# Rows kept on chip between the two row stages of each block, and the last rows joined with the feed-forward

**Profiler page.** One profiled execution on the slowest core, in us unless ns is written; L12 is line 12 of the kernel. 1 busy time (PEld: TensorE's weight loads), 2 busy tenths in 40 slices (PEclk: granted clock), 3 DMA queues, 4 the chain that ended last, 5 costly groups with the idle time before them and its releaser, 6 DMA issues. The chain is left out here.

```text
span 3167.0 us, 38923 instructions
## 1 busy us (share of the span) xinstructions
PE 2596.0 (82%) x13585; PEld 2216.3 (70%) x13585; DVE 1887.2 (60%) x3559; ACT 1357.7 (43%) x2706; POOL 1145.4 (36%) x886
## 2 busy tenths in 40 slices
PE   3999999538573499988989988899888899864999
PEld 3777777328463387876878866778767789653997
DVE  2888888633843536765457755367654577615862
ACT  1556555401343235644346643356543466412431
POOL 2888888774613003231012221032310122322420
PEclk9999999759686699999999998999989999885999
DMA  7434443129377311012111022120122110323101
GB/s 242 83 80 76 76 76 73 11 60 287 81 240 221 95 54 44 17 56 91 62 50 48 15 83 93 35 65 17 50 87 73 49 34 16 95 85 84 51 21 33
DMA packets 183064, 246.03 MB, mean 78 GB/s; under 512 B 110269, under 2 KB 118904, under 8 KB 175443
## 3 DMA queue, kind: packets, MB, share of 16 engines
q1 hardware_dynamic: 91312, 196.19, 21.0%
q0 software_dynamic: 91552, 47.27, 7.4%
HBM read 189.90 MB, written 52.95 MB: 77 GB/s over the span
## 5 line engine op out<-in xcount | busy, mean ns | idle before, releaser
L2106 POOL TENSOR_SCALAR prob<-prob,rden,linked 125x1250 f32<-125x1250 f32 x160 | 224.1, 1401 | 946.8 <-DVE rden L2073 946.8
L579 POOL DMA_INDIRECT pairs<-late_cnt,late_idx x160 | 359.8, 2249 | 105.8 <-DMA pairs<-late_cnt,late_idx 53.3
L2024 ACT CAST prob_high<-ps 125x375 fp32r<-125x375 f32 (+1 forms) x480 | 231.3, 504 | 266.5 <-PE ps L1986 266.2
L2065 DVE CUSTOM_DVE_ANT_0 prob<-ps,mask 125x1250 f32<-125x1250 f32 x160 | 233.1, 1457 | 127.1 <-PE ps L1962 114.6
L2078 DVE TENSOR_TENSOR prob_low<-ps,prob_high 125x375 fp32r<-125x375 f32 (+1 forms) x480 | 270.2, 586 | 46.7 <-ACT prob_high L2024 46.7
L538 PE MATMUL ps<-onehot,mhi 125*128 125x512 f32 (+1 forms) x960 | 252.8, 373 | 20.7 <-DVE onehot L426 20.6
L1975 PE MATMUL ps<-ident,prob 125*125 125x125 f32 x1600 | 252.2, 273 | 17.4 <-POOL prob L2106 10.7
L338 POOL DMA_INDIRECT Hg<-h_rows,dsti x160 | 224.8, 1405 | 102.9 <-issue 98.5
L1975 PEld LDWEIGHTS ps<-ident,prob 125*125 125x125 f32 x1600 | 232.4, 187 | 29.8 <-POOL prob L2106 22.9
L538 PE MATMUL ps<-onehot,mlo 125*128 125x512 f32 (+1 forms) x960 | 244.3, 363 | 0.0
L2016 ACT ACTIVATE prob<-prob,top 125x1250 f32<-125x1250 f32 x160 | 214.6, 1341 | 44.2 <-DVE top L2065 36.2
(11 more groups left out here) (405 smaller groups left out, 6130.0 us busy)
## 6 DMA issues: line engine op xcount, KB each, us to landing
mask<-mask_d SPq DMA_DIRECT2D x40, 546.9 KB
g_row<-g_d SPq DMA_DIRECT2D x80, 250.0 KB
g_d<-g_row SPq DMA_DIRECT2D x70, 250.0 KB
sg_wd<-L_ffn_Wd SPq DMA_DIRECT2D x32, 512.0 KB, 6.7
w_ring<-L_ffn_Wd SPq DMA_DIRECT2D x16, 1024.0 KB, 7.5
w_ring<-L_ffn_Wu SPq DMA_DIRECT2D x16, 1024.0 KB, 11.2
pairs<-zeros POOLq DMA_DIRECT2D x18, 625.0 KB, 25.2
keyrow<-keys_d SPq DMA_DIRECT2D x40, 244.1 KB
```

The costliest lines, as they stand in the source:

```text
L579: nc.gpsimd.indirect_dma_start(pairs[a][:, :], bass.IndirectOffsetOnAxis(T.E.late_idx[:, c:c + 1], 0), T.E.late_cnt[:, c:c + 1], None, com ...
L2024: s.copy(M.pt[0][:, n % 3, 0:w], T.ps[0:P, 3 + n % 4, 0:w]).then_inc(high, 1)
L2065: v.tensor_tensor_reduce(M.prob[:, r, :], S(u)[0:P, 0:N], M.mask[:, it % MASKS, :], 1.0, 3.0e38, ALU.add, ALU.min, M.top[:, r:r + 1]).then ...
L2106: nc.gpsimd.tensor_scalar(M.prob[:, r, :], M.prob[:, r, :], M.rden[:, r:r + 1], T.linked[:, it:it + 1], ALU.mult, ALU.mult).then_inc(norme ...
```

**Starting point.**

| what | us |
|---|---|
| three timed runs, median | 3167.38 (3164.61 to 3171.53) |
| profiled execution, its own time / its span | 3168.78 / 3167.0 |
| stage "attn to mlp" of one block, first load to last unit | 2696.6 to about 2792 |
| its first to last adds of rows (L1811), last block | 2704.1 to 2757.5, ten tiles |
| stage "mlp to qkv" of one block, first to last adds of rows (L1811) | 2352 to 2407.9, ten tiles |
| stage "mlp to final" with the join after it | about 2792 to 2864 |
| feed-forward, from its first load to its first unit of products (L2366) | 2863.8 to 2907.8 |
| TensorE, one tile of a 512-wide product of three passes (L1475, twelve matmuls) | 3.3 |
| TensorE, the two condition matmuls and the transposes of a tile (L1637, L690) | 1.2 |
| TensorE, one unit (L1466), 500 columns | 3.3 |
| rounding a 128x512 piece on ScalarE (L1698) / its low part on VectorE (L1802) | 0.61 / 0.68 |
| low part of 128x500 on GpSimd (L1590), alone; bias of a tile on GpSimd (L1603) | 1.2; 1.3 |
| VectorE's low part of the condition weights (L1852), beside a busy GpSimd / alone | 2.19 / 1.22 |

**Computes.**

```python
for i in range(4):                      # graph network, 4 heads of 128
    y = cond_layer_norm(x, cond, s1_w[i], s1_b[i], b1_w[i], b1_b[i])
    y = sparse_attention(y, src, dst, wq[i], bq[i], wk[i], bk[i], wv[i], bv[i], wo[i], bo[i])
    x = x + y
    y = cond_layer_norm(x, cond, s2_w[i], s2_b[i], b2_w[i], b2_b[i])
    y = relu(y @ m_w1[i] + m_b1[i]) @ m_w2[i] + m_b2[i]
    x = x + y
...
x = x + graph_net(layernorm(x), ...)
# feed-forward, hidden size 1408, weights quantised to -s, 0, s in groups of 128
x = x + (silu(y @ gate.T) * (y @ up.T)) @ down.T    # y = layernorm(x)
```

**Modification.** Ten tiles `kept` take the place of the ring of four: "attn to mlp" loads each tile once in two transfers (112 and 13 rows), "mlp to qkv" finds them on chip and only stores them. The bias of the second product is added by GpSimd (`carry`) in "attn to mlp", after a tile has been centred; in the last block `carry` also adds the tile of `x_d`. GpSimd takes the subtraction that makes the low part of the first weights (`split`) from VectorE. The stage "mlp to final" is gone; its product is made at the start of the feed-forward's stage, tile by tile with the norm and the transposes, while the first weights are quantised. The first rounding of `h` there is issued before the last unit's gating is done.

```diff
@@ -1508,6 +1507,9 @@
...
+        kept = [47712 + 2048 * t for t in range(6)] + [105056 + 2048 * t for t in range(4)]
+        self.kept = [at(f"kept_{t}", off, [P, D]) for t, off in enumerate(kept)]
+        self.x = at("x_row", 32032, [P, 3, D])
...
@@ -1550,35 +1553,27 @@
             @block.sync
             def _(sp):
                 def load(t):
-                    if t >= 4:
-                        if norm:
-                            sp.wait_ge(centered, t - 3)
-                        sp.wait_ge(gst[t % 4], 16 * (t // 4))
-                    sp.dma_start(g(t), g_d[t * P:(t + 1) * P, :]).then_inc(g_in[t % 4], 16)
-                    if sink == "final":
-                        if t >= 2:
-                            sp.wait_ge(biased, t - 1)
-                        sp.dma_start(M.y[:, t % 2, :], x_d[t * P:(t + 1) * P, :]).then_inc(x_in[t % 2], 16)
-                ahead = 2 if sink == "final" else 4
-                if pe_source:
+                    wide(sp, g(t), g_d[t * P:(t + 1) * P, :], g_in[t])
+                if source == "attn":
                     load(0)
                     load(1)
-                if norm:
-                    loads(sp, cw_in, b_in, w_in)
-                if pe_source:
-                    for t in range(2, ahead):
+                loads(sp, cw_in, b_in, w_in, bias_in)
+                if source == "attn":
+                    for t in range(2, NT):
                         load(t)
+                if last:
+                    for t in range(NT):
+                        if t >= 3:
+                            sp.wait_ge(summed, 2 * (t - 2))
+                        wide(sp, M.x[:, t % 3, :], x_d[t * P:(t + 1) * P, :], x_in[t % 3])
+                if source == "mlp":
                     for t in range(NT):
                         sp.wait_ge(added, t + 1)
-                        sp.dma_start((g_d if norm else x_d)[t * P:(t + 1) * P, :], g(t)).then_inc(gst[t % 4], 16)
-                        if t + ahead < NT:
-                            load(t + ahead)
-                if norm:
-                    late(sp, cw_ready, cw_next, made, a_in, unit_made, v_in)
-                if pe_source:
-                    for t in range(NT - 4, NT):
-                        sp.wait_ge(gst[t % 4], 16 * (t // 4 + 1))
-                else:
+                        wide(sp, g_d[t * P:(t + 1) * P, :], g(t), stored)
+                late(sp, cw_ready, cw_next, made, a_in, unit_made, v_in)
+                if source == "mlp":
+                    sp.wait_ge(stored, 32 * NT)
+                elif source == "first":
                     sp.wait_ge(T.spilled, 64)
...
@@ -1589,22 +1584,40 @@
...
+                def carry(t):
+                    pool.wait_ge(centered, t + 1)
+                    if last:
+                        pool.wait_ge(x_in[t % 3], 32 * (t // 3 + 1))
+                        nc.gpsimd.tensor_tensor(g(t), g(t), M.x[:, t % 3, :], ALU.add).then_inc(summed, 1)
+                        pool.wait_ge(summed, 2 * t + 1)
+                    if t == 0:
+                        pool.wait_ge(bias_in, 16)
+                    nc.gpsimd.tensor_tensor(g(t), g(t), bvo[:, 2, :], ALU.add).then_inc(summed, 1)
+
+                def split(k):
+                    pool.wait_ge(b_high, k + 1)
+                    nc.gpsimd.tensor_tensor(M.b[1][:, k, :], M.raw_b[:, k, :], M.b[0][:, k, :].bitcast(F32),
+                                            ALU.subtract).then_inc(b_cut, 1)
+                if source == "attn":
+                    o_lo(0)
                     for t in range(NT):
-                        if source == "attn" and t + 1 < NT:
+                        if t + 1 < NT:
                             o_lo(t + 1)
-                        pool.wait_ge(g_in[t % 4], 16 * (t // 4 + 1))
-                        if sink == "final":
-                            pool.wait_ge(x_in[t % 2], 16 * (t // 2 + 1))
-                            nc.gpsimd.tensor_tensor(g(t), g(t), M.y[:, t % 2, :], ALU.add).then_inc(spare, 1)
-                            pool.wait_ge(spare, t + 1)
+                        pool.wait_ge(g_in[t], 32)
                         nc.gpsimd.tensor_tensor(g(t), g(t), bias, ALU.add).then_inc(biased, 1)
+                        if 2 <= t < KD + 2:
+                            split(t - 2)
+                        if t >= 6:
+                            carry(t - 6)
+                    for t in range(NT - 6, NT):
+                        carry(t)
+                else:
+                    for k in range(KD):
+                        split(k)
 
             @block.tensor
             def _(pe):
-                order = units() if norm else []
+                order = units()
 
                 def src(t):
                     if t >= 2:
...
@@ -1842,6 +1840,8 @@
                         v.tensor_tensor(M.h[1][:, f, n0:n0 + nn], M.hs[:, n % 2, 0:nn], M.h[0][:, f, n0:n0 + nn].bitcast(F32),
                                         ALU.subtract).then_inc(h_cut, 1)
                     elif m == 1:
+                        if source == "mlp":
+                            dve.wait_ge(stored, 32 * NT)
                         dve.wait_ge(h_high, n - 12 + 2)
...
@@ -1861,8 +1861,6 @@
                         finish(t - 8)
                     if t >= 3:
                         low(t - 3)
-                    if 3 <= t < KD + 3:
-                        split(M.raw_b, M.b, b_high, b_cut, -DH ** -0.5 if three else 1.0, [t - 3])
                 scales(NT - 1)
                 modulate(NT - 2)
...
@@ -2145,13 +2143,13 @@
             return loads, late
 
         def mlp_loads(L, last):
-            def loads(sp, cw_in, b_in, w_in):
+            def loads(sp, cw_in, b_in, w_in, bias_in):
                 sp.dma_start(flat(M.raw_b), one(par("m_w1", L))).then_inc(w_in, 16)
                 sp.dma_start(bqk[:, 3, :], one(par("m_b1", L))).then_inc(b_in, 16)
+                sp.dma_start(bvo[:, 2, :], bro("m_b2", L)).then_inc(bias_in, 16)
...
@@ -2164,14 +2162,14 @@
                 sp.dma_start(flat(M.raw_a), one(par("wo", L))).then_inc(rest_in, 16)
                 sp.dma_start(bvo[:, 1, :], bro("bo", L)).then_inc(rest_in, 16)
             attention(nc, T, M, mask_d, rest, 32)
-            rows_stage(nc, T, M, "attn", "mlp", g_d, x_d, *mlp_loads(L, last), bvo[:, 1, :], bqk, bvo)
+            rows_stage(nc, T, M, "attn", "mlp", g_d, x_d, *mlp_loads(L, last), bvo[:, 1, :], bqk, bvo, last=last)
 
         rows_stage(nc, T, M, "first", "qkv", g_d, x_d, *qkv_loads(0, True), None, bqk, bvo)
         with nc.Fori(0, 3) as L:
             attend(L, False)
-            rows_stage(nc, T, M, "mlp", "qkv", g_d, x_d, *qkv_loads(L + 1, False), bvo[:, 2, :], bqk, bvo)
+            rows_stage(nc, T, M, "mlp", "qkv", g_d, x_d, *qkv_loads(L + 1, False), None, bqk, bvo)
         attend(3, True)
-        rows_stage(nc, T, M, "mlp", "final", g_d, x_d, None, None, bvo[:, 2, :], bqk, bvo)
+    return M
 
...
                     v.tensor_tensor(g, g, T.ps[:, 2 * (u % 2) + 1, 0:nn], ALU.mult).then_inc(inner, 1)
 
-                def center(t):
-                    if t >= 3:
-                        dve.wait_ge(turned, t - 2)
-                    v.tensor_scalar(y[:, t % 3, :], T.X[:, t, :], T.mv[:, t, 0:1], T.rstd[:, t:t + 1],
-                                    ALU.subtract, ALU.mult).then_inc(row, 1)
+                def sum_rows(t):
+                    dve.wait_ge(src_made, t + 1)
+                    v.tensor_tensor(X(t), T.ps[0:P, source_bank(t), :], X(t), ALU.add).then_inc(summed, 1)
+                    dve.wait_ge(summed, t + 1)
+                    do(v.bn_stats(T.stats[:, t, :], X(t)))
+                    v.bn_aggr(T.mv[:, t, :], T.stats[:, t, :]).then_inc(row, 1)
+
+                def scales(t):
+                    dve.wait_ge(std_s, t + 1)
+                    do(v.reciprocal(T.rstd[:, t:t + 1], T.std[:, t:t + 1]))
+                    v.scalar_tensor_tensor(shift[:, t:t + 1], T.mv[:, t, 0:1], -1.0, T.rstd[:, t:t + 1],
+                                           ALU.mult, ALU.mult).then_inc(scale_s, 1)
...
@@ -2302,24 +2316,25 @@
...
-                choose(0)
-                dve.wait_ge(x_in, 32)
-                norm_rows(nc, T.X, T.stats, T.mv, chain)
-                chain.settle()
-                dve.sem_inc(stats_s, 1)
-                dve.wait_ge(std_s, 1)
-                do(v.reciprocal(T.rstd[:], T.std[:]))
-                for t in range(NT + 1):
-                    if t < NT:
-                        center(t)
+                    v.tensor_tensor(X(t), T.ps[0:P, 4 + t % 4, :], X(t), ALU.add).then_inc(added, 1)
+
+                for t in range(NT):
+                    sum_rows(t)
                     if t >= 1:
-                        low_y(t - 1)
-                dve.wait_ge(turned, NT)
-                low_w(0)
+                        scales(t - 1)
+                    if t == 1:
+                        measure(0)
+                    if t in (2, 3):
```

(138 more changed lines are left out.)

28 lines of the change are left out of this document (8 added, 20 removed).

**Outcome.** The edit saved 4.9% of the run time.

The kernel takes 3014.6 us (median of four runs, 3007.9 to 3022.8) where the kernel before takes 3166.3: the ratio is 0.9514, with a 95% interval of 0.9498 to 0.9529. It is 152 us faster. The profiled execution after has a span of 3021.0 us, 146 us less than the 3167.0 before; it was the slowest of the four, which is why the spans differ by less than the medians.

What follows compares the result with a forecast made beforehand. The prediction held that adds waiting for GpSimd's bias, and that for the load of old rows, set the pace, not TensorE, which also idled around the end stage. 3167 less 37, 65 and plus 9 is 3074 us, between 3052 and 3100.

Steps and rivals of the forecast that it cites:

- attn to mlp: Stage run four times: GpSimd's split delays its next o_low and bias, 2 us lost each time, 8 to 10 in all.
- mlp to qkv: Stage run three times: with rows on chip some five tiles go at TensorE's 4.5 us, 12 us gained each, 37 in all.
- The join: Last unit to first of the feed-forward: end stage merged in, about 54 us in place of 116, 62 us gained.
- The overlap at the end of the kernel: End of the kernel: overlap there gives 3 us more, beside the 62.
- The cycle: Tiles 2 to 5 of "attn to mlp": ScalarE's rounding, then GpSimd's split, o_low and bias, 7.1 us a tile against 5.9.
- sign of a slower kernel: All four "attn to mlp" stages: GpSimd-ScalarE cycle over 12 us for most tiles, VectorE slowed, giving 3200 us; chance of slower 0.03.

**Why the prediction was wrong.**

**The main cause.** In the kernel before, rows travelled in transfers of 125 rows, and the sync engine's queue waited for each store to land, 7.3 us on average, before it issued the next load. That wait, not TensorE, set 7.4 us a tile. Cutting each transfer in 112 + 13 rows and changing nothing else took the kernel from 3173.2 to 3040.9 us; keeping the rows on chip and joining the stages, with transfers of 125 rows, took it to 3018.9; the change, which does both, to 3014.6 beside 3166.3. So most of the gain is this wait taken off the path. By stretches of the traces, the width alone gave 24 us from the last unit of the graph network to the first of the feed-forward, 45 in "mlp to qkv" and what follows it, and 63 in "attn to mlp"; the change gave 78, 58 and 12. The join thus adds 54 us that the width does not give, and "attn to mlp" gives back 51, because there the split on GpSimd takes the place of the wait. No run keeps the rows without joining the stages, so these two are told apart by the stretches alone.

**The steps that failed.** The prediction added up three terms, 37 us less, 62 less and 9 more; they measured 58.5 less, 78.3 less and 12.1 less, so it was 59 us too careful. In the first two the mechanism was right and the size was off; in the third the sign was wrong. It named the wait of the adds as one for the load of the old rows, and did not look at what the load itself waited for. For the first two terms that did no harm, since the change removes both waits, but it could not have told that the width of the transfers alone would do most of the work, nor that "attn to mlp" stood to gain as much as it did.

**"mlp to qkv": forecast 37 us less in three blocks, measured 58.5.** The mechanism was right, and the term was mis-sized. The pace with the rows on chip was taken as 3.3 us for the product of a tile and 1.2 us for condition and transposes, 4.5 us, and 7.9 us with a unit of the next product, so that the last tiles would gain nothing. The 3.3 us were the durations of three trace rows added up, and these overlap. The starts stand 2.86 us apart with the instruction behind them, the tiles 3.7 us, and with a unit 6.4 us. The trace before could have shown it: its last two tiles, each with a unit, already stood 7.4 and 7.2 us apart, less than the 7.9 us given to TensorE. From the first to the last tile the stage took 36.7 us instead of 54 to 55; some 5 us more were gained in what follows it in the three blocks.

**The join: forecast 62 us, measured 78.3.** Half of the miss is a wrong boundary: the last unit before the end stage was put at about 2792 us and ended at 2784.1, so that 123.7 us stood there and not 116. The rest is the new stretch, 45.4 us and not 54: the ten tiles stood 4.0 us apart on average (adds from 2724.8 to 2760.8) with the quantisation between them, which had been given 8 us on top. VectorE's two halves of the choice (L2277) took 2.3 and 1.9 us. The overlap at the end of the kernel was put at 3 us and brought 2.1.

**"attn to mlp": forecast 9 us lost, measured 12 us gained.** The cycle itself was right: 7.1 us a tile were forecast for the tiles under the split (its terms, 3.3, 1.2, 1.2 and 1.3, add up to 7.0) and 7.0 measured, and from the first to the last tile the four stages took 58.2, 53.0, 53.0 and 52.2 us where they had taken 53.0 to 53.5, 3 us more in all. The step that failed is the rest of each stage, which was put at nothing: from its last tile to the first of the next stage it took 31.0, 31.0 and 32.5 us instead of 35.5, 36.7 and 36.2. Part of that is seen: the first add of "mlp to qkv" came 5.9 us after TensorE began there, held by GpSimd's bias, and now comes 4.5 us after, held by the product alone (3.1 us in the first two blocks, where the product ran at the upper level of the clock). The other part, 2.4 us in the third block from the last add to the last unit's end, goes with a granted clock of 1.00 instead of 0.88 in that stretch; no run separates it.

**One slow tile.** The prediction's sign of a slower kernel was VectorE slowed beside GpSimd, and it showed once. In the first block two adds stand 11.1 us apart. A VectorE operation on a 125x1 tile, 0.16 us in most of its 80 executions, took 7.52 us there, until an unbroken run of GpSimd's operations ended, and TensorE was then idle for 4.4 us:

```profile
1429.13 7.52 DVE L1819 SCALAR_TENSOR_TENSOR shift<-mv,rstd 125x1 f32<-125x1 f32 x1
...
1432.89 3.74 POOL L1595 TENSOR_TENSOR kept<-kept,bvo 125x512 f32<-125x512 f32 x3
```

GpSimd's run ended at 1436.63 and VectorE's operation at 1436.65. L1595 is the bias in `carry`, which the change gave GpSimd. In the later blocks of this trace the same operation took 1.3 us at most, and no run tests it alone, so the cause is read from these times only.

**What the split costs.** The part of the change that moves it to GpSimd works against the rest. With the split back on VectorE and all else as after, the kernel took 2978.7 us, 36 us less (39 by the ratios to the kernel before); the tiles of "attn to mlp" that had stood 7.0 us apart then stood 3.6 to 5.8. The forecast had counted the split's loss against the 5.9 us a tile of the kernel before, and not against the pace that the stage could reach once its loads were early.

**The clock.** A group of four 512-column matmuls took 1.91 us at the lower level of the clock (1.2 GHz) and 1.09 us at the upper (2.4 GHz), in both traces. As a share of full speed, the mean granted TensorE clock rose from 0.88 to 1.00 in "mlp to qkv" of the third block, and the mean of the run from 0.908 to 0.927, with TensorE nearly without a gap in that stage. The prediction had no term for it. How much of the 152 us it is was not separated from the shorter waits.

**What to carry to other kernels.**

When a tile waits for a load, ask what the load waited for: read the queue's own waits, since a queue that waits for a store before each load turns the landing of one transfer into the pace of the stage. Give transfers a number of rows that spreads well (112 + 13 instead of 125), loads first: that alone brought 132 us here. And size a pace from the distance between starts in the trace, not from durations of pipelined matmuls added up; before work is handed to an engine that is mostly idle, see what stands behind it in that engine's order.

**What the runs showed of the hardware.**

The landing of the same 250 KB hung on the number of rows in a transfer: with both directions in 125 rows the queue waited 7.3 us for a store on average, in 115 + 10 rows 6.4 us, in 112 + 13 rows 2.6 us. While such transfers were in flight, the 16 DMA engines were busy for 0.32 of the time with 125 rows and for 0.75 with 112 + 13. The Trainium skill, page "DMA: Bandwidth & Descriptors", section "Why a DMA increments its semaphore by 16 and not by 1", says that a transfer is split over the largest number up to 16 that divides the size of its slowest dimension on both sides. That is 5 engines for 125 and for 115 rows, 16 for 112 and 13 for 13. The run with 115 rows agrees with it, and so does the share of 0.32, as five of 16 engines are 0.31; which engines they were does not show in a trace.

A store's landing also depends on the load issued just ahead of it on the same queue: 7.3 us behind a load of 125 rows, 4.7 us behind a wide one, the store being the same. The Trainium skill, the same page, section "Queues, rings and completion order", says that each DMA engine takes its descriptors in ring order. By that rule, a store that uses the same few engines waits for the load's share, and these two runs agree.

On GpSimd the subtraction of a 128x512 piece takes 1.28 us where VectorE takes 0.68. In the 7.0 us cycle its place in GpSimd's order costs more than that: GpSimd stood idle for 3.35 us until ScalarE's rounding was done, with the next tile's work behind the subtraction.

A VectorE operation that mostly takes 0.16 us took 7.52 us once while GpSimd worked without a pause, and ended 0.02 us after GpSimd did. One of GpSimd's operations takes 1.3 us, so it lasted over several of them.
